# The tanh gate of the one-head attention layers, moved from the softmax reciprocal to the values

### What is the reference?

```python
# layer 0
scores = (layernorm(x) @ Wq + bq) @ (ctx @ Wk + bk).T / sqrt(256)      # + mask
x = x + tanh(g_xattn[0]) * (softmax(scores) @ (ctx @ Wv + bv))
...
# layer 3
scores = (layernorm(x) @ Wq.T + bq) @ (ctx @ Wk.T).T / sqrt(256)
x = x + tanh(g_xattn[3]) * (softmax(scores) @ (ctx @ Wv.T + bv) @ Wo.T + bo)
```

### What does the change do?

The bias row is multiplied by the gate once, before the layer: for layer 0 in a new VectorE operation, for layer 3 in the ScalarE copy that already made the row. The copy of each batch's values becomes bank times gate plus row. The multiply of the two reciprocals by the gate, and one drain, go. In layer 0 the two waits for the values' transfer and the tanh move ahead of the key row's last operation.

```diff
@@ ScalarE, once, before layer 3
-            copy(rows[:, ROWS.index("o3"), :], psum[7][:, 0:D]).then_inc(su["col_sb"], 1)
+            nc.scalar.activation(rows[:, ROWS.index("o3"), :], psum[7][:, 0:D], ACT.Copy, scale=tg[:, 3:4]).then_inc(su["col_sb"], 1)
@@ VectorE, take_values, each batch
-                    V.tensor_tensor(V1[0:SK, k % 2, :], psum[k % 2][0:SK, 256:512], rows[0:SK, ROWS.index("v0" if L == 0 else "o3"), :],
-                                    ALU.add).then_inc(one["V_sb"], 1)
+                    V.scalar_tensor_tensor(V1[0:SK, k % 2, :], psum[k % 2][0:SK, 256:512], tg[0:SK, L:L + 1],
+                                           rows[0:SK, ROWS.index("v0" if L == 0 else "o3"), :], ALU.mult, ALU.add)\
+                     .then_inc(one["V_sb"], 1)
@@ VectorE, add_output, each batch
                     V.reciprocal(rs[:, k % 2, 0:TB], sm[:, k % 2, 0:TB])
-                    v.drain()
-                    V.tensor_scalar(rs[:, k % 2, 0:TB], rs[:, k % 2, 0:TB], tg[:, L:L + 1], None, ALU.mult)
                     v.drain()
                     v.wait_ge(one["y_ps"], b0 + k + 1)
@@ VectorE, once, before layer 0
                         V.tensor_scalar(m0_r[0:1, :], m0_i[0:1, :], 0.0, NEG, ALU.is_equal, ALU.mult)
+                        v.wait_ge(load["values"], 32)
+                        v.wait_ge(su["tanh"], 1)
+                        V.tensor_scalar(rows[:, ROWS.index("v0"), :], rows[:, ROWS.index("v0"), :], tg[:, 0:1], None, ALU.mult)
                         v.wait_ge(su["row_sb"], 1)
                         v.drain()
                         V.scalar_tensor_tensor(krow[0:1, :], krow[0:1, :], bqk[0:1, :], m0_r[0:1, :], ALU.add, ALU.add)\
                          .then_inc(su["krow"], 1)
-                        v.wait_ge(load["values"], 32)
-                        v.wait_ge(su["tanh"], 1)
                     take_values(0)
```

### Where does the old version spend its time?

The page is one execution under the profiler, slowest core; times in us unless marked ns, Lnnn a source line. Parts: engine busy times, 40 slices in busy tenths (PEclk is TensorE's granted clock), DMA queues, the critical chain, the costliest instruction groups (busy, mean ns, idle before and its releaser), DMA issues.

```text
span 862.0 us, 15303 instructions
## 1 busy us (share of the span) xinstructions
PE 826.5 (96%) x5870; PEld 641.8 (74%) x5870; DVE 460.8 (53%) x1245; ACT 332.7 (39%) x642; POOL 218.3 (25%) x248
## 2 busy tenths in 40 slices
PE   8999999999999998899999999979999988799996
PEld 7875676588888886677777777656778777688885
DVE  3784875400132327677777868765998885000000
ACT  3345112213232324554565556556455434122211
POOL 1212333021243310010003102114765226121212
PEclk9999999999999999999999999999999999999999
DMA  7143801035464456000000000000000113354542
GB/s 246 26 147 123 295 2 52 26 138 213 139 232 136 122 165 239 2 2 1 2 2 2 2 1 2 2 2 1 1 2 2 38 38 106 117 186 144 184 141 23
DMA packets 35427, 71.14 MB, mean 83 GB/s; under 512 B 10642, under 2 KB 25370, under 8 KB 30491
## 3 DMA queue, kind: packets, MB, share of 16 engines
q1 hardware_dynamic: 28489, 60.46, 19.9%
q0 software_dynamic: 6144, 8.31, 5.0%
q10 hardware_dynamic: 722, 1.39, 0.4%
HBM read 55.50 MB, written 14.80 MB: 82 GB/s over the span
## 4 chain that ended last, share of the span: by engine, by line
PE 82%; DVE 8%; issue 3%; DVEq 2%; ACT 2%; DMA 1%; another core or an unknown queue 1%; POOL 1%; POOLq 0%; ACTq 0%; SPq 0%
PE banks L673 74%; DVE small L2163 2%; PE banks L1220 2%; PE banks L1302 1%; PE banks L820 1%; PE banks L1234 1%; PE banks L1037 1%; ACT arena L1629 1%; PE banks L1258 1%; DVE arena L1757 1%; PE banks L1111 1%; ACT arena L1411 1%; PE banks L769 1%; DVEq L2164 0%
## 5 line engine op out<-in xcount | busy, mean ns | idle before, releaser
L673 PE MATMUL banks<-arena 32*120 32x256 f32 (+6 forms) x1848 | 167.5, 374 | 12.2 <-DVE arena L1831 4.6
L1411 ACT ACTIVATE arena<-banks 128x512 f32<-128x512 f32 (+4 forms) x183 | 105.7, 597 | 159.0 <-PE banks L673 42.7
L673 PEld LDWEIGHTS banks<-arena 32*120 32x120 f32 (+5 forms) x1848 | 105.2, 162 | 42.9 <-issue 16.4
L673 PE MATMUL banks<-ffw,arena 128*128 128x256 f32 (+2 forms) x640 | 117.3, 338 | 0.3 <-DVE x L1735 0.3
L673 PE MATMUL banks<-arena,ew 128*128 128x256 f32 x512 | 113.2, 379 | 0.7 <-ACT arena L1411 0.7
L673 PE MATMUL banks<-ew,arena 128*128 128x256 f32 x512 | 113.3, 379 | 0.0
L673 PEld LDWEIGHTS banks<-arena,ew 128*128 128x128 f32 x512 | 97.2, 190 | 14.6 <-ACT arena L1411 1.4
L673 PEld LDWEIGHTS banks<-ew,arena 128*128 128x128 f32 x512 | 96.2, 190 | 12.5
L673 PEld LDWEIGHTS banks<-ffw,arena 128*128 128x128 f16 (+1 forms) x640 | 84.4, 135 | 24.5 <-issue 3.1
L2163 DVE TENSOR_REDUCE small<-banks 128x16 f32<-128x1920 f32 x32 | 69.0, 2157 | 18.2 <-PE banks L673 18.0
L1629 ACT ACTIVATE arena<-banks,mcol 120x2048 f32<-120x2048 f32 x32 | 63.1, 1973 | 16.2 <-PE banks L673 16.2
(11 more groups left out here) (258 smaller groups left out, 1256.3 us busy)
## 6 DMA issues: line engine op xcount, KB each, us to landing
ew<-in_w SPq DMA_DIRECT2D x32, 1024.0 KB
xrow<-arena SPq DMA_DIRECT2D x1, 2064.0 KB, 22.2
zrow<-arena SPq DMA_DIRECT2D x8, 256.0 KB, 2.2
ffw<-in_shared SPq DMA_DIRECT2D x2, 1024.0 KB, 7.3
acc<-x SPq DMA_DIRECT2D x4, 512.0 KB, 3.6
ffw<-in_tern SPq DMA_DIRECT2D x2, 1024.0 KB, 7.9
out<-x SPq DMA_DIRECT2D x8, 256.0 KB
arena<-xrow SPq DMA_DIRECT2D x7, 258.0 KB, 4.3
```

The lines of the kernel that those rows point to most:

```text
L673: return pe.matmul(o, l, r, start=a, stop=b)
L1411: return nc.scalar.activation(o, i_, ACT.Copy)
```

### What were the times without the change?

| what | value |
|---|---|
| median of 3 runs | 865.02 us (863.92 to 871.77) |
| profiled execution | 863.74 us, span 862.0 us |
| TensorE busy | 826.5 us (96%) |
| VectorE busy | 460.8 us (53%) |
| ScalarE busy | 332.7 us (39%) |
| VectorE in 20 to 62 us, inside layer 0 | 32.71 of 42 us |
| VectorE in 650 to 725 us, mostly layer 3 | 61.47 of 75 us |
| mean granted TensorE clock | 0.997 |

### Faster or slower?

The edit hardly moved the run time (+0.44%).

The changed kernel is slower. 42 timed executions of each kernel gave these times; the ratio is 1.0044, with a 95% interval of 1.0029 to 1.0060.

What follows compares the result with a forecast made beforehand. TensorE, busy 96%, was taken to set most of the span, with VectorE nearer to setting the pace in the last layer. Gains of 0.3 and 0.8 less 0.2 gave 0.9 us off: 864.1 us, between 861.8 and 866.8.

Steps and rivals of the forecast that it cites:

- Two or three of the eight gain, some 0.8 us: Last layer (layer 3): of eight removed multiplies only two or three shorten the path, since the output's add also awaits TensorE's values product.
- 0.3 us in layer 0: First layer: the removed multiply and drain stand on TensorE's chain of waits once, at the last full batch, worth 0.30 us.
- the batch that the prediction named: The first layer's last full batch, where the removed multiply and drain were said to be on the chain, worth 0.30 us.
- The larger copy gives back 0.2 us: Values' copy grows from 0.41 us to 0.44 to 0.48, giving back some 0.2 us on about four batches where VectorE sets the pace.
- the bias row's scaling is free: New scaling, under 0.4 us, falls into VectorE's 1.70 us wait for the key row; scaling in ScalarE's existing copy is free.
- 0.3 + 0.8 - 0.2 = 0.9 us off: Whole kernel: first layer's gain plus last layer's gain, less what the larger values' copy gives back.
- a three-operand copy 0.2 us dearer on each batch's hand-over: Slower case: copy costs 0.2 us more at all 16 hand-overs of banks to TensorE, multiplies hidden in waits; 868.2 us, chance 0.02.

### Why was the prediction wrong?

The prediction was 864.1 us, 0.9 us faster than before, within 861.8 to 866.8. The kernel is 0.44% slower, with a median of 870.68 against 867.96 us and a mean 3.84 us higher.

The main cause is a collision between VectorE and GpSimd in the ternary block of layer 2, which the change does not edit. An add of VectorE with both tensors in SBUF took 0.48 us before, when it started 0.19 us ahead of a product of 1024 columns on GpSimd. It took 2.12 us after, when it started 0.15 us behind it, and TensorE waited 2.2 us for it and not 0.3. With one wait that keeps the two apart, the changed kernel's mean fell from 3.84 to 1.28 us above the kernel before (-0.12 to 2.73). With 15 empty drains (instructions that only take a place in VectorE's stream) ahead of layer 1, which put all later instructions back in their old places in that stream, it fell to 0.19 us (-1.55 to 1.89), and the lowest time to 863.36 us against 863.40. A delay of 0.46 us ahead of that add, in the kernel before, cost 3.5 us of mean (2.2 to 4.9) without anything of the change. One run fits less well: 113 empty drains in the kernel before brought about the same pause and collision and raised the lowest time by 2.7 us, but the mean by only 1.17 us (-0.14 to 2.59).

- **"Two or three of the eight gain, some 0.8 us" in layer 3, 0.3 us in layer 0.** Layer 3's share was too high: with the change there alone TensorE came 0.4 us earlier to the end of that layer. Layer 0's was right in size: TensorE had gained 0.35 us by 56 us. At the batch that the prediction named, VectorE's output add followed its reciprocal 0.27 us sooner. But right behind that a pause of VectorE had moved in front of the values' copy, which had 0.53 us idle ahead of it where 0.16 was the rule; TensorE waited 1.0 us for VectorE's normalized rows and not 0.6, and by 96 us layer 0 had lost 0.64 us, more than it had gained.
- **The larger copy gives back 0.2 us; the bias row's scaling is free.** The sizes are right: the copy takes 0.48 in place of 0.42 us, and the scaling's 0.33 us lie in a wait that had 1.44 us left. What the copies gave back on the path was not measured by itself.
- **The step that failed is the sum, "0.3 + 0.8 - 0.2 = 0.9 us off".** It took every row behind layer 0 as shifted and otherwise unchanged. Between 96 and 600 us that held, all engines 0.5 us ahead. Then 15 records fewer in VectorE's stream put its pause of 0.4 us, which comes at each 128th record, on the chain to an add that had been only 0.19 us ahead of GpSimd's product. The sum had no term for that: 1.9 us in the trace.
- **The way to a slower kernel that was named, a three-operand copy 0.2 us dearer on each batch's hand-over, did not happen**: it is 0.06 us dearer. The slower kernel came by a way the prediction had no term for.
- **The range** also had no room for the spread of single executions: the kernel before alone, in 42 executions, covered 863.47 to 872.29 us, and its shorter executions are as a rule those with the higher mean clock. The three timed executions that the prediction started from had a median of 865.02, near the low end; the 42 have 867.96, so that even a gain of exactly 0.9 us would have ended at 867.1, above the range.

Of the mean's 3.84 us, the collision itself is 1.9 to 2.0 us of TensorE's time in every trace that has it. The profiled execution of the change lost 1.6 us more at 1.2 GHz right behind the collision, but of the four profiles with a collision only two dropped there: so the share of the clock is seen, not separated. That the loss from 705 to 722 us, 2.6 us in the changed kernel's trace, belongs to the change is not shown; in the profile with layer 3 alone changed the clock stayed up there.

### What carries over to other kernels?

When a change takes instructions out of one engine, look beyond its own stage for pairs of instructions on VectorE and GpSimd, both reading SBUF, that start within a few tenths of a microsecond of each other; their order is part of the kernel's time. One wait keeps them apart, though here it brought the mean down and not the lowest time. If a small edit has an effect far from where it acts, find the first matmul whose offset between the two traces jumps, and put the instruction count back with empty drains in idle time to tell the edit from its place in the stream. Where single executions spread by 1% with the clock, compare lowest times and means of many, not the median of three.

### What did the runs show of the hardware?

- VectorE pauses for 0.3 to 0.4 us at each 128th record of its stream (records 63, 191, ... 1343, 1471), and nothing in the waits explains it; putting 15 or 113 drains into the stream moved the pause to the operation computed in advance. It does not show where the engine was waiting anyway. That it is the fetch of the next instructions is inferred from the transfers of 8,192 bytes nearby, not shown.
- Of two instructions on VectorE and GpSimd that both read SBUF, the one that starts first hardly pays: the 0.48 us add was stretched to 2.01 to 2.12 us when it started 0.15 to 0.27 us behind the product, and the product only from 1.99 to 2.14 us when it started 0.19 us behind the add. The stretched add ended 0.28 us after the product in all four profiles; so it costs what is left of the product, and it shows as a long duration and not as a wait. The kernel before has this too, off TensorE's path: the same add at 628.79 us took 1.16 us beside an add of 1.09 us that GpSimd had begun 0.21 us earlier, and ended 0.28 us after it.
- After 2.2 us of idle time TensorE's granted clock fell to half in two of the four profiles that had this wait (610 to 620 us: 0.85 in the changed kernel), and not in the other two.
